# Two token halves through the last five stages of a six-stage kernel: half A staggered against half B

### What does this kernel compute?

```python
def layer(x, ctx_2048, mask, ...):                 # x: (8, 32, 256), ctx_2048: (8, 512, 256)
    x = x + _L0_xattn_ref(_layernorm(x, axis=-1), ctx_2048, ...)
    x = x + _L0_attn_ref(_layernorm(x, axis=-1), ...)
    x = x + _L0_ffn_ref(_layernorm(x, axis=-1), L0_ffn_Wr, L0_ffn_Wg, L0_ffn_Wu, L0_ffn_Wd)
    x = x + _L1_xattn_ref(_layernorm(x, axis=-1), ctx_2048, mask_BxS2_bk0)
    x = x + _L1_attn_ref(_layernorm(x, axis=-1), L1_attn_Wq, L1_attn_Wk, L1_attn_Wv, L1_attn_Wo)
    x = x + _L1_ffn_ref(_layernorm(x, axis=-1), L1_ffn_lut, ...)

# _L0_ffn_ref: 8 experts, top 2
        for e in range(NUM_EXPERTS):
            w_e = jnp.where(selected == e, router_probs, 0.0).sum(axis=-1, keepdims=True)
            g = jnp.einsum('bsh,hi->bsi', hidden_states, Wg[e])
            g = jnp.clip(jax.nn.silu(g), -SWIGLU_LIMIT, SWIGLU_LIMIT)
            u = jnp.einsum('bsh,hi->bsi', hidden_states, Wu[e])
            h = jnp.einsum('bsi,ih->bsh', g * u, Wd[e])
            out = out + h * w_e
# _L1_xattn_ref: a masked read of the context
        scores = jnp.einsum('bsd,bmd->bsm', hidden_states, memory_tokens) * scale
        attn = jax.nn.softmax(jnp.where(memory_mask[:, None, :], scores, neg_inf), axis=-1)
        readout = jnp.einsum('bsm,bmd->bsd', attn, memory_tokens)
# _L1_attn_ref: 16 query heads of 16, 4 key heads, rotary on 8 of 16
        attn = jax.nn.softmax(jnp.einsum('bshd,bthd->bhst', q, k) * scale, axis=-1)
        out = jnp.einsum('bhst,bthd->bshd', attn, v)
        return out.reshape(b, s, HIDDEN) @ Wo
# _L1_ffn_ref: gate, up and down with weights lut[idx], inner width 688, silu(gate) * up
```

### What was edited?

Experts 4 and 5 are worked through by halves too, so that there are four items of both halves, then A's items of experts 4 to 7, then B's. A's norm, turn and scores of the masked read stand between B's last items. From there on A's stage stands beside B's stage before it, in the lists of TensorE, VectorE and ScalarE. ScalarE loads its tables more often for that: around A's first norm between items 8 and 9, and around B's last norm. PSUM banks are dealt anew, and the buffer `probs` is reserved from the tail's start. There were 14 products of `keep_clock` at two places behind the experts; there are 22 at five places. The functions of the rotary and feed-forward stages are cut into smaller pieces (values apart from keys and queries, `ffn_in` by parts) so that they can be placed. The diff, cut to the orders and tables:

```diff
-    ("rotact", 4 * 1024, LATE, LATE), ("probs", 2 * TT * NK, LATE, LATE),
...
-        ITEMS = [(e, (0, 1)) for e in range(NE - 2)] + [(e, (j,)) for j in range(TT) for e in (NE - 2, NE - 1)]
+        ITEMS = [(e, (0, 1)) for e in range(4)] + [(e, (j,)) for j in range(TT) for e in range(4, NE)]
...
-            return n - 2 if n < 8 else n - 4
+            return n - 6 if n in (8, 9) else n - 2
 
         def gate_bank(n):
-            return {8: 6, 9: 0}.get(n, 2 * (n % 2))
-
-        TURNED = {(3, 0): 2, (3, 1): 3, (4, 0): 4, (4, 1): 5, (5, 0): 1, (5, 1): 5}
-        SCORED, PROBED, READ, KEYED, ASKED, VALUED = (6, 7), (0, 1), (2, 3), (6, 1), (7, 2), (0, 3)
-        MIXED, PROJECTED = ((0, 1, 2, 3), (4, 5, 6, 7)), (0, 4)
-        HIDDEN, SUMMED = ((2, 3, 6, 7), (0, 1, 4, 5)), (2, 3)
+            return 2 * (n % 2)
+
+        TURNED = {(3, 0): 6, (3, 1): 1, (4, 0): 3, (4, 1): 3, (5, 0): 1, (5, 1): 2}
+        SCORED, PROBED, READ, KEYED, ASKED, VALUED = (7, 2), (0, 5), (6, 1), (7, 1), (4, 5), (0, 7)
+        MIXED, PROJECTED = ((0, 2, 4, 6), (0, 2, 4, 6)), (3, 0)
+        HIDDEN, SUMMED = ((3, 5, 7, 1), (6, 0, 3, 5)), (4, 2)
...
-            for n in range(2, 7):
+            for n in range(2, 10):
                 gate_up(n)
                 down(n - 1)
-            gate_up(7)
-            gate_up(8)
-            down(6)
-            gate_up(9)
-            down(7)
-            down(8)
-            down(9)
...
+            gate_up(10)
             turn_half(3, 0)
+            down(9)
+            gate_up(11)
             pe.wait_ge(ld_w["keysT"], 16 * B)
             read_scores(0)
+            down(10)
+            down(11)
+            turn_probs(0)
+            pe.wait_ge(ld_w["keys"], 16 * B)
+            read_mix(0)
+            keep_clock(4, 3)
             turn_half(3, 1)
             read_scores(1)
-            turn_probs(0)
-            pe.wait_ge(ld_w["keys"], 16 * B)
-            pe.wait_ge(moe_added, 11)
-            read_mix(0)
-            turn_probs(1)
-            read_mix(1)
+            turn_half(4, 0)
...
                 pe.wait_ge(rot_ready, j + 1)
+                pe.wait_ge(v_ready, j + 1)
                 if j:
-                    pe.wait_ge(rsc_shift, 1)
+                    pe.wait_ge(oT_ready_act, 1)
...
-            turn_half(4, 0)
-            pe.wait_ge(sc_shift, 2)
             pe.wait_ge(ld_w["rot"], 64)
             rotary_inputs(0)
+            rotary_values(0)
+            turn_probs(1)
+            read_mix(1)
+            rotary_scores(0)
+            keep_clock(5, 7)
             turn_half(4, 1)
-            rotary_scores(0)
             rotary_inputs(1)
+            rotary_mix(0)
+            rotary_values(1)
+            keep_clock(2, 3)
+            rotary_out(0)
             rotary_scores(1)
-            keep_clock(7, 1)
-            rotary_mix(0)
-            rotary_out(0)
-            keep_clock(7, 2)
-            rotary_mix(1)
-
-            def ffn_in(j):
+            keep_clock(6, 7)
...
             turn_half(5, 0)
-            rotary_out(1)
-            pe.wait_ge(rsc_shift, 2)
             for m in range(2):
                 pe.wait_ge(lut_added[m], 16 * (LUTN // 2 - 1))
-            ffn_in(0)
-            turn_half(5, 1)
-            ffn_in(1)
+            ffn_in(0, 0)
+            rotary_mix(1)
+            ffn_in(0, 1)
+            rotary_out(1)
             pe.wait_ge(lut_added[2], 16 * (LUTN // 2 - 1))
             ffn_down(0)
+            keep_clock(5, 6)
+            turn_half(5, 1)
+            ffn_in(1, 0)
+            ffn_in(1, 1)
             ffn_down(1)
...
+            nc.scalar.preload_act_table(ACT.Silu)
+            for n in range(len(ITEMS)):
+                silu(n)
+                if n + 2 < 4:
+                    hi_of_experts(n + 2)
+                if 1 <= n <= 3:
+                    leaf(act, LUTN // 2 - 1, n - 1)
+                if n == 8:
+                    nc.scalar.preload_act_table_set("natural_log_exp_and_others")
+                    half_rstd(3, 0)
+                    nc.scalar.preload_act_table(ACT.Silu)
+            nc.scalar.preload_act_table_set("natural_log_exp_and_others")
             read_exponentials(0)
             copy_probs(0)
+            half_rstd(3, 1)
+            half_rstd(4, 0)
             read_exponentials(1)
+            copy_values(0)
             copy_probs(1)
-            half_rstd(4, 0)
             half_rstd(4, 1)
-            copy_values(0)
             rotary_exponentials(0)
+            turn_heads(0)
             copy_values(1)
+            half_rstd(5, 0)
             rotary_exponentials(1)
-            turn_heads(0)
-            half_rstd(5, 0)
+
+            def ffn_silus(j, p):
+                t = slice(128 * j, 128 * j + 128)
+                i0, i1 = FFN_PARTS[p]
+                act.wait_ge(ffn_full, 4 * j + 2 * p + 1)
+                nc.scalar.activation(sgf[:, i0:i1, t], bank(HIDDEN[j][2 * p], 4, 128)[:, 0:i1 - i0, :], ACT.Silu)\
+                    .then_inc(ffn_silu, 1)
+
+            nc.scalar.preload_act_table(ACT.Silu)
+            ffn_silus(0, 0)
             turn_heads(1)
+            ffn_silus(0, 1)
+            nc.scalar.preload_act_table_set("natural_log_exp_and_others")
             half_rstd(5, 1)
             nc.scalar.preload_act_table(ACT.Silu)
-            for j in range(TT):
-                t = slice(128 * j, 128 * j + 128)
-                for p, (i0, i1) in enumerate(FFN_PARTS):
-                    act.wait_ge(ffn_full, 4 * j + 2 * p + 1)
-                    nc.scalar.activation(sgf[:, i0:i1, t], bank(HIDDEN[j][2 * p], 4, 128)[:, 0:i1 - i0, :], ACT.Silu)\
-                        .then_inc(ffn_silu, 1)
+            ffn_silus(1, 0)
+            ffn_silus(1, 1)
...
-            for n in range(2, 7):
+            for n in range(2, 9):
                 activate(n)
-                if n + 2 < NE - 2:
-                    lo_of_experts(n + 2)
                 add_expert(n - 1)
                 if n < 5:
                     term(dve, LUT_STEPS + 1, n - 2)
-                if n == 4:
+                if n == 5:
                     dve.wait_ge(mask_ready, 1)
                     step(nc.vector.tensor_reduce(attends, mask, AX, ALU.max))
-            activate(7)
-            activate(8)
-            add_expert(6)
+
+            def experts_done(j):
+                dve.wait_ge(moe_added, 9 + 4 * j)
+                nc.vector.memset(nt[:, 29:30], 0.0).then_inc(x_ready, 1)
+
+            experts_done(0)
+            half_stats(3, 0)
             activate(9)
-            add_expert(7)
-            dve.wait_ge(moe_added, 9)
-            nc.vector.memset(nt[:, 29:30], 0.0).then_inc(x_ready, 1)
-            half_stats(3, 0)
             add_expert(8)
             half_normal(3, 0)
+            activate(10)
             add_expert(9)
-            dve.wait_ge(moe_added, 11)
-            nc.vector.memset(nt[:, 29:30], 0.0).then_inc(x_ready, 1)
             read_half(3, 0)
-            half_stats(3, 1)
-            half_normal(3, 1)
+            activate(11)
+            add_expert(10)
...
-            masked_scores(0)
-            read_half(3, 1)
-            read_maxima(0)
-            masked_scores(1)
-            read_maxima(1)
-            read_weights(0)
-            add_read(0)
-            half_stats(4, 0)
-            read_weights(1)
-            half_normal(4, 0)
-            read_half(4, 0)
-            add_read(1)
-            half_stats(4, 1)
-            half_normal(4, 1)
...
+            masked_scores(0)
+            read_maxima(0)
+            add_expert(11)
+            experts_done(1)
+            half_stats(3, 1)
+            read_weights(0)
+            half_normal(3, 1)
+            add_read(0)
+            half_stats(4, 0)
+            read_half(3, 1)
+            half_normal(4, 0)
+            masked_scores(1)
+            read_maxima(1)
+            read_half(4, 0)
             rotate_keys(0)
+            read_weights(1)
+            rotate_queries(0)
+            add_read(1)
+            half_stats(4, 1)
+            rotary_shift(0)
+            half_normal(4, 1)
             read_half(4, 1)
-            rotate_queries(0)
-            rotary_shift(0)
+            rotary_sums(0)
+            rotary_weights(0)
             rotate_keys(1)
             rotate_queries(1)
-            rotary_sums(0)
-            rotary_weights(0)
-            rotary_shift(1)
             add_rotary(0)
             half_stats(5, 0)
+            rotary_shift(1)
+            half_normal(5, 0)
+            read_half(5, 0)
             rotary_sums(1)
-            half_normal(5, 0)
             rotary_weights(1)
-            read_half(5, 0)
+            ffn_products(0, 0)
+            ffn_products(0, 1)
             add_rotary(1)
             half_stats(5, 1)
             half_normal(5, 1)
             read_half(5, 1)
-
-            for j in range(TT):
-                t = slice(128 * j, 128 * j + 128)
-                for p, (i0, i1) in enumerate(FFN_PARTS):
```

(138 more changed lines are left out.)

### What did one profiled run look like?

How to read it: one execution, slowest core, us unless ns; L and a number is a source line. 1 busy time by engine, 2 the same in 40 slices (tenths; PEclk the granted TensorE clock), 3 DMA queues, 4 the chain that set the end, 5 groups by cost and what they waited for, 6 DMA issues and landing times.

```text
span 467.8 us, 6904 instructions
## 1 busy us (share of the span) xinstructions
PE 430.2 (92%) x2430; PEld 300.3 (64%) x2430; DVE 363.0 (78%) x761; ACT 258.0 (55%) x806; POOL 26.4 (6%) x33
## 2 busy tenths in 40 slices
PE   5987999979999999999999999998997899888597
PEld 2442444667887675767667775876584799736386
DVE  5888685849799869699799988976868798657631
ACT  1465889997553777766987586582113371231120
POOL 0000000000120000100001010100100021000000
PEclk9999999999999999999999999999989899999889
DMA  8267020314201105683645733893639679130000
GB/s 313 94 234 306 0 90 1 115 67 168 81 0 46 46 10 144 129 300 73 155 113 106 185 76 68 192 308 129 135 80 332 240 260 238 34 114 2 1 1 22
DMA packets 14047, 58.57 MB, mean 125 GB/s; under 512 B 1792, under 2 KB 2496, under 8 KB 12480
## 3 DMA queue, kind: packets, MB, share of 16 engines
q1 hardware_dynamic: 10992, 41.66, 24.0%
q0 software_dynamic: 3024, 16.52, 18.0%
HBM read 41.40 MB, written 0.26 MB: 89 GB/s over the span
## 4 chain that ended last, share of the span: by engine, by line
PE 73%; DVE 13%; ACT 11%; issue 2%; DMA 1%; DVEq 0%; ACTq 0%
PE PS L458 12%; PE PS L431 9%; PE PS L433 9%; PE PS L432 9%; PE PS L1713 3%; PE PS L478 3%; PE PS L1096 3%; ACT raw_dt.float L1845 3%; PE PS L1232 3%; PE PS L1742 2%; PE PS L505 2%; ACT raw_dt.float L1825 2%; PE PS L1078 2%; PE PS L467 1%; PE PS L1081 1%
## 5 line engine op out<-in xcount | busy, mean ns | idle before, releaser
L578 ACT ACTIVATE sq_dt.float<-PS 128x128 bf16<-128x128 f32 x256 | 67.1, 280 | 29.0 <-PE PS L433 22.2
L458 PE MATMUL PS<-s_dt.float,ctx_ring_dt.float 128*128 128x512 f32 x128 | 57.7, 593 | 1.3 <-DVE px_dt.float L812 1.3
L431 PE MATMUL PS<-wkc_dt.float32r,ctx_hi_dt.float32r 128*128 128x512 f32 x128 | 53.6, 419 | 1.5 <-ACT sq_dt.float L578 1.2
L578 ACT ACTIVATION_READ_ACCUMULATOR sq_dt.float<-PS 128x1 f32 x256 | 53.7, 211 | 0.0
L433 PE MATMUL PS<-wkc_dt.float32r,ctxT_ring_dt.float32r 128*128 128x512 f32 x128 | 50.2, 392 | 0.0
L432 PE MATMUL PS<-wkT_dt.float32r,ctx_hi_dt.float32r 128*128 128x512 f32 x128 | 50.2, 392 | 0.0
L1713 PE MATMUL PS<-wch_dt.float,xs_dt.float 128*128 128x512 f32 x96 | 42.2, 594 | 0.7 <-DVE xs_dt.float L1948 0.7
L458 PEld LDWEIGHTS PS<-s_dt.float,ctx_ring_dt.float 128*128 128x128 f32 x128 | 23.6, 190 | 25.0 <-issue 23.0
L655 ACT ACTIVATE luttmp_dt.float<-low_bit_dt.float,vec_dt.float,small_dt.float 128x1536 f32<-128x1536 uint8 x24 | 38.5, 1654 | 2.0 <-DMA lutw_dt.float<-luttmp_dt.float 2.0
L662 DVE SCALAR_TENSOR_TENSOR luttmp_dt.float<-idx_dt.float,luttmp_dt.float 128x1536 f32<-128x1536 uint8 x21 | 36.4, 1751 | 0.0
L431 PEld LDWEIGHTS PS<-wkc_dt.float32r,ctx_hi_dt.float32r 128*128 128x128 f32 x128 | 24.0, 187 | 14.0 <-ACT sq_dt.float L578 8.7
(11 more groups left out here) (294 smaller groups left out, 882.3 us busy)
## 6 DMA issues: line engine op xcount, KB each, us to landing
lutw_dt.float<-luttmp_dt.float POOLq DMA_DIRECT2D x21, 768.0 KB, 6.4
wch_dt.float<-in_chunks SPq DMA_DIRECT2D x6, 1024.0 KB, 4.9
ctxT_ring_dt.float<-in_ctxT SPq DMA_DIRECT2D x8, 512.0 KB, 3.9
ctx_ring_dt.float<-in_ctx SPq DMA_DIRECT2D x8, 512.0 KB, 3.4
keysT_dt.float<-in_ctxT SPq DMA_DIRECT2D x8, 512.0 KB, 7.8
keys_dt.float<-in_ctx SPq DMA_DIRECT2D x8, 512.0 KB, 7.5
luttmp_dt.float<-in_idx SPq DMA_DIRECT2D x3, 768.0 KB, 5.8
zu_dt.float<-in_wproj SPq DMA_DIRECT2D x1, 2048.0 KB, 7.3
```

Source lines behind the costliest of these rows:

```text
L431: nc.tensor.matmul(o, x_hi, hi[:, c, :], start=c == 0, stop=False)
L458: last = nc.tensor.matmul(bank(5 + c), keysr[k][:, t, c * 128:c * 128 + 128], sS[k][:, t, :], start=t == 0, stop=t == KT - 1)
L578: last = nc.scalar.activation(sq[:, (4 * hf + g) * D:(4 * hf + g + 1) * D], bank(hf)[:, g * D:(g + 1) * D], ACT.Square, accum_out=ssq[:, k ...
```

### What were the times without the change?

| | |
|---|---|
| median of 3 executions | 472.26 us (472.26 to 474.9) |
| the profiled execution | 469.32 us, its span 467.8 us |
| TensorE busy | 430.2 us (92%) |
| VectorE busy | 363.0 us (78%) |
| ScalarE busy | 258.0 us (55%) |
| GpSimd busy | 26.4 us (6%) |
| mean granted TensorE clock | 0.985 of full |
| chain that ended last | PE 73%, DVE 13%, ACT 11%, issue 2%, DMA 1% |

### What was expected?

The prediction took TensorE's waits at the joints, in the 60.9 us behind the last expert product, as the bound. Terms +1.6 +1.5 -2.5 -2 +2 gave about +0.6, taken as +0.7: 473.0 us, between 465.5 and 479.5.

### What happened to the run time?

New time over old: 1.0133, so slower.

| | before | changed |
|---|---|---|
| median | 472.38 us (472.26 to 475.28, 5 runs) | 479.45 us (475.85 to 480.01, 5 runs) |
| ratio | | 1.0133, 95% interval 1.0093 to 1.0173 |
| the profiled execution, its span | 469.32 us, 467.8 us | 475.85 us, 474.3 us |
| TensorE busy | 430.2 us | 434.0 us |
| VectorE busy | 363.0 us | 361.4 us |

The changed kernel takes 7.1 us more. Executions of one kernel lie some 5 us apart here, so that intervals are about 0.4% wide to either side.

The account below looks back on a forecast made before the run.

Parts of the forecast that it names:

- The sign: For the whole kernel: slower than before by about 0.7 us; chances 0.29 faster, 0.44 within 1%, 0.27 slower.
- A time more than 1% above before: The whole kernel's slower case, given a chance of 0.27, beside 0.44 for within 1% and 0.29 for faster.
- Two more splits cost TensorE 1.6 us.: Experts 4 and 5 by halves: with some overlap each split costs TensorE 0.8 us, 1.6 us for both.
- Two table loads around A's first norm, 1.5 us.: ScalarE's order: A's norm sits between two items with two loads of 1.28 us; item 9 waits, counted as 1.5 us.
- The slow stretch at 440 us goes, 2 us.: Behind the experts, 440 to 450 us: the slow products at granted clock 0.66 disappear, saving some 2 us.
- the strongest case for a gain: Behind the experts: staggering covers both long waits, clock stays full through the last norms, 6 us more back, 466.5 us.
- The dummies fill waits and cost next to nothing.: TensorE behind the experts: dummy products only fill its waits, at a cost of next to nothing.
- A's rotary output comes 2 to 3 us later, and no gain is booked for the overlap.: VectorE's single queue delays A's rotary output about 2 to 3 us, B's more; no gain booked for rotary/feed-forward overlap.
- 2 to 3 us of joints covered: A's first scores start beside B's experts, covering some 2 to 3 us of joints; entered in the sum as -2.5.
- B's final norm stands alone, 2 us.: At the end, B's last norm stands alone before its own feed-forward, handing back about 2 us of wait.

### Why was the prediction right in its range and short of the loss?

The forecast was 473.0 us, 0.7 us above the 472.26 us known then, in a range of 465.5 to 479.5. It came to 479.45 us, against 472.38 before: a ratio of 1.0133 (1.0093 to 1.0173), slower by 7.1 us and at the very edge of the range.

The sign was the forecast one; the size was ten times the forecast, and only the width of the range held it, by 0.05 us. A time more than 1% above before had been given a chance of 0.27.

**The main cause.** It is the staggered order behind the experts, not the split of experts 4 and 5 by halves. With these experts by halves but the old order behind them the ratio to before is 0.9991 (0.9956 to 1.0026); with the staggered order it is 1.0133. The order does what it was made for, as the 5.7 us that TensorE had waited for rotary weights and turned heads are gone. But TensorE now waits 7.0 us for norms that VectorE reaches late, where it had waited 1.4, and after three waits its products are slow, at granted clocks of 0.83, 0.83 and 0.85 over 10 us each.

Two edits win most of the loss back. Thirty more dummy products in the three waits bring the ratio to 1.0046 (1.0003 to 1.0089), though the norms come no sooner; so this gain is the clock's. Two norms placed ahead of two of the three steps of the rotary shift bring it to 1.0027 (0.9990 to 1.0064). Both together give 1.0042 (1.0013 to 1.0072), about what either gives alone, so they reach for the most part one loss of 4 to 5 us from two sides. What they win back is not the same as what the change brought in, since the old order has slow products as well.

What came in can be estimated from the rows of the two profiles, which differ by 7.2 us from the first product down to the end: the splits 1.4 us, the table loads at A's first norm some 1.5, and 4.0 behind the last expert product, of which 1.8 are more time at the low clock (4.3 against 2.5) and some 1.5 are dummies where no wait was. The waits themselves hardly grew there, 12.8 us against 12.4. Only the first two of these terms were seen in a kernel with one change; the shares of clock and dummies are read from the trace alone.

**"Two more splits cost TensorE 1.6 us."** With the halves alone the experts took 1.4 us longer in the trace. The time of that kernel does not show it (interval of nearly 2 us either way), and 0.5 us came back as a shorter wait behind the experts. Right as a term.

**"Two table loads around A's first norm, 1.5 us."** Right. With copies in place of the logarithm and exponential, and no loads, TensorE reached the turn of A's norm 1.78 us behind the start of the item before it, instead of 3.31. The Trainium skill, "ScalarE: Activation LUTs", section "What ACT_TABLE_LOAD costs", puts a switch at about 2.66 us with the drain; by that two would cost some 5.3 us, an estimate. In this trace each load takes 1.28 us and the next activation starts 0.02 us behind it, so the two take 2.6 us of ScalarE, and the trace decides.

**"The slow stretch at 440 us goes, 2 us."** This is the step that failed. The slow stretch had been read as belonging to one wait, that of 3.35 us for the rotary weights, and was to go with it. The wait went, and slow products stood behind others: after waits of 1.88, 2.94 and 2.65 us the read of A took 3.05 us against 1.93, B's rotary inputs 4.3 us from start to start against 2.8, A's first 32 feed-forward products 5.4 against 3.7; together some 4.3 us, where the old order lost some 2.5. Instead of 2 us won, about 2 were lost. The Trainium skill, "TensorE: Matmul & The Clock Gate", Part 1, section "What's actually happening", says that activity releases the throttle and that the default state is throttled; the trace agrees, with granted clocks of 0.83, 0.83 and 0.85 in the three stretches against 1.00 from 411 to 449 us with more dummies. The same step carried the strongest case for a gain, that both long waits are covered, the clock stays full and the time falls to 466.5 us: the waits were covered, the clock did not stay full. (Its 6 us below the forecast of 473.0 would be 467.0.)

**"The dummies fill waits and cost next to nothing."** Both halves of it are off. The groups of 5 and 6 ahead of the two long waits cost nothing, but last only 1.3 and 1.5 us and leave waits of 2.9 and 2.7 us behind them. The other eleven stand where the next work is ready or nearly so: the five ahead of B's last norm run until 462.38 us, though the norm was done at 461.67, and with the groups of four and two the loss is some 1.5 us, an estimate from the trace. No run left them out.

**"A's rotary output comes 2 to 3 us later, and no gain is booked for the overlap."** VectorE's list was read right, and the size was too small: A's rotary output started at 443.06 us instead of 437.01, and 6.7 us later when counted from the first product down, of which some 3 are the splits and the table loads, counted by themselves. It was booked as a gain forgone, while it shows as waiting: B's rotary inputs, which followed A's rotary scores by 0.4 us in the old order, follow them by 5.6 in the new one, with five dummies and the turn of the norm as TensorE's only work in between. The "2 to 3 us of joints covered" at A's first scores were not kept: behind the last expert product 62.8 us pass instead of 60.9, with 2.1 us less of work left.

**"B's final norm stands alone, 2 us."** Half of it. Between A's last product down and B's first feed-forward product lie 1.8 us (461.46 to 463.28), where between A's and B's feed-forward products lay 0.7 before (453.38 to 454.12). Of the 1.1 us more, 0.7 are the dummies that hold the norm up.

### What carries over to other kernels?

When two halves are staggered so that one's late stage stands beside the other's early one, walk through the list of the engine that serves both, and put what the other engine waits for (here the norm of 1 us) ahead of what it doesn't (the rest of the softmax of the other half). Look at what TensorE has to do while a norm is under way: a gap that the old order did not have costs its own length, and can cost slow products behind it. A count of dummies fits one order only. Take it anew from the trace of the new order, place by place: none where the work behind is ready, and a little less than the wait elsewhere, since in one profile of the old order 20 dummies, put where 7 had left a wait of 3.35 us, ran 1 us beyond its end.

### What did the runs show of the hardware?

The clock behind the same wait isn't the same in each execution. After 1.88 us of wait, a turn and 0.78 us more of wait, the read of A took 3.05 us in the changed kernel and 1.93 us in the one with the norms first, whose work up to there is the same. The Trainium skill, "TensorE: Matmul & The Clock Gate", Part 1, section "What's actually happening", calls the number and the duration of slow products variable from run to run, and these two rows agree. So one profile does not price such a stretch; the ratios over many executions do.

Dummy products run at the low clock too. Behind the same wait of 2.03 us for the turned heads and the same rotary output, seven of them took 1.67 us in the kernel before, at a granted clock of 1.00 (438 to 440 us), and 2.85 us in the one with the halves alone, at 0.57 (439 to 442 us).
